# Turning the first batch's held chunks of x during its statistics

### What is the reference?

```python
pat_k = pattern @ Wk.T + bk
qry = einsum('bnld,ed->bnle', gn(x), Wq) + bq      # gn: 32 groups of 4 channels, over the image
weight = softmax(einsum('kd,bnld->bnlk', pat_k, qry) / sqrt(128))
out = x + einsum('bnlk,kd->bnld', weight, pattern)  # x: (8, 200, 288, 128) float32
```

### What was edited?

The 30 groups of the first batch's ten held chunks are all turned before the first mean product, into the ten places of x_sb, and their logits read them there. The steps 0 to 29 then turn nothing. The first load into each place of the ring waits for the logits of the chunk that lay there. The statistics of the second batch begin their pairs at other steps during the first batch (the same last step).

```diff
--- before.py
+++ after.py
@@ -26,6 +26,11 @@
 EPS = 1e-5
 RING = 3
 BANKS = 2
+
+
+TURNED_AHEAD = HELD * GROUP_CHUNK
+STATS_FROM_FIRST = (0, 36, 61, 85, 110, 134)
+RING_READ_LEAD = 3
 LOWEST = -3.0e38
 
 TURN_LAG = 3
@@ -47,7 +52,7 @@
     assert C == P and K == P
     tokens = H * W_
     assert tokens == P * CHUNKS * CHUNK_T
-    assert SLABS == 2 * SLAB_BUFS
+    assert SLABS == 2 * SLAB_BUFS and XBUFS == HELD
     CW = C // NG
     W1 = C + 1
     inv_sqrt_d = float(C) ** -0.5
@@ -156,6 +161,13 @@
             cols = slice(k % GROUP_CHUNK * TILES * C, (k % GROUP_CHUNK + 1) * TILES * C)
             return chunk_place(b, k // GROUP_CHUNK)[:, cols]
 
+        def x_columns(g):
+
+            if g < TURNED_AHEAD:
+                a, i = divmod(g, GROUP_CHUNK)
+                return x_sb[:, a, i * TILES * P:(i + 1) * TILES * P]
+            return xT_sb[:, g % RING, :]
+
         def tile(ap, buf, t, width=P, step=P):
             return ap[:, buf, t * step:t * step + width]
 
@@ -183,8 +195,6 @@
                     wait_pair(0, (j - SLAB_BUFS) // 2)
                 for i in range(SLAB_CHUNKS):
                     load_piece(0, j, i)
-            for i in range(XBUFS):
-                load_again(i)
             for j in range(HELD_FROM - SLAB_BUFS):
                 wait_pair(0, (j + SLAB_BUFS) // 2)
                 for i in range(SLAB_CHUNKS):
@@ -212,8 +222,17 @@
                     wait_pair(b + 1, (j - SLAB_BUFS) // 2)
                 load_piece(to, j % SLABS, i)
 
+            def load_first(i):
+
+                wait_group(sp, logits_ready, i * GROUP_CHUNK + GROUP_CHUNK - 1)
+                load_again(i)
+
+            for i in range(RING_READ_LEAD):
+                load_first(i)
             for w in range(B * CHUNKS):
                 b, a = divmod(w, CHUNKS)
+                if w + RING_READ_LEAD < XBUFS:
+                    load_first(w + RING_READ_LEAD)
                 wait_stored(w)
                 refill(w)
                 load_ahead(b, a)
@@ -268,9 +287,10 @@
                 act.dma_start(dst, src).then_inc(consts_loaded, 16)
 
             def evacuate_x(g):
-                wait_group(act, logits_ready, g - RING)
+                if g >= TURNED_AHEAD:
+                    wait_group(act, logits_ready, g - RING)
                 act.wait_ge(x_turned, g + 1)
-                act.activation(xT_sb[:, g % RING, :], xT_ps[:, g % BANKS, 0:TILES * P],
+                act.activation(x_columns(g), xT_ps[:, g % BANKS, 0:TILES * P],
                                ACT.Copy).then_inc(x_cols, 1)
 
             def scale(g):
@@ -293,8 +313,10 @@
                 act.dma_start(out_chunks[b * CHUNKS + input_chunk(a)],
                               chunk_place(b, a)).then_inc(out_stored[w % STORES], 16)
 
+            for g in range(TURNED_AHEAD):
+                evacuate_x(g)
             for s in range(G + STORE_LAG):
-                if s < G:
+                if TURNED_AHEAD <= s < G:
                     evacuate_x(s)
                 if s >= STORE_LAG and (s - STORE_LAG) % GROUP_CHUNK == GROUP_CHUNK - 1:
                     store((s - STORE_LAG) // GROUP_CHUNK)
@@ -389,10 +411,11 @@
 
             def stats_due(b, k):
 
-                if b + 1 >= B or k >= STATS_FROM[PAIRS]:
+                begin = STATS_FROM if b else STATS_FROM_FIRST
+                if b + 1 >= B or k >= begin[PAIRS]:
                     return []
-                p = max(i for i in range(PAIRS) if STATS_FROM[i] <= k)
-                at, span = k - STATS_FROM[p], STATS_FROM[p + 1] - STATS_FROM[p]
+                p = max(i for i in range(PAIRS) if begin[i] <= k)
+                at, span = k - begin[p], begin[p + 1] - begin[p]
                 return [(p, group) for group in range(NG * at // span, NG * (at + 1) // span)]
 
             for p in range(PAIRS):
@@ -492,7 +515,7 @@
                     bias_product(b)
                 pe.wait_ge(x_cols, g + 1)
                 for t in range(TILES):
-                    last = pe.matmul(tile(logit_ps, g % BANKS, t), tile(xT_sb, g % RING, t), M_sb[:, b % 2, :],
+                    last = pe.matmul(tile(logit_ps, g % BANKS, t), x_columns(g)[:, t * P:(t + 1) * P], M_sb[:, b % 2, :],
                                      start=True, stop=True)
                 last.then_inc(logits_ready, 1)
 
@@ -511,12 +534,17 @@
                                      start=True, stop=True)
                 last.then_inc(mixed, 1)
 
+            for g in range(TURNED_AHEAD):
+                if g % (SLAB_CHUNKS * GROUP_CHUNK) == 0:
+                    j = HELD_FROM + g // (SLAB_CHUNKS * GROUP_CHUNK)
+                    pe.wait_ge(slab_loaded[j % SLAB_BUFS], 16 * SLAB_CHUNKS * (j // SLAB_BUFS + 1))
+                turn_x(g)
             mean_product(0)
             moment_products(0)
             bias_product(0)
             pe.wait_ge(norm_dve, NORM_DVE)
             for s in range(G + MIX_LAG):
-                if s < G:
+                if TURNED_AHEAD <= s < G:
                     turn_x(s)
                 if 0 <= s - 1 < G:
                     logits(s - 1)
```

### Where does the old version spend its time?

One profiled execution on the slowest core, in us unless ns is written; L12 is line 12 of the kernel. 1 busy time (PEld: TensorE's weight loads), 2 busy tenths in 40 slices (PEclk: granted clock), 3 DMA queues, 4 the chain that ended last, 5 costly groups with the idle time before them and its releaser, 6 DMA issues.

```text
span 2512.5 us, 72695 instructions
## 1 busy us (share of the span) xinstructions
PE 2410.4 (96%) x21672; PEld 2407.3 (96%) x21672; DVE 2223.6 (88%) x10958; ACT 2086.8 (83%) x6001; POOL 1227.1 (49%) x1241
## 2 busy tenths in 40 slices
PE   0499999999999999999999999999999999999998
PEld 0499999999999999999999999999999999999998
DVE  6899998999989998999989999899998999877776
ACT  0288888888888888888888888888888888888887
POOL 0154545545555555455455454554555545545454
PEclk9999999999999999999999999999999999999999
DMA  9868886788868888688876888768886787534563
GB/s 391 340 232 296 307 288 245 252 299 299 295 223 275 296 299 294 214 286 299 296 274 222 302 297 292 258 240 298 305 289 233 265 297 270 199 134 171 190 208 125
DMA packets 162383, 665.52 MB, mean 265 GB/s; under 512 B 18256, under 2 KB 18640, under 8 KB 162000
## 3 DMA queue, kind: packets, MB, share of 16 engines
q1 hardware_dynamic: 103680, 424.72, 49.8%
q10 hardware_dynamic: 58320, 236.15, 24.5%
HBM read 424.87 MB, written 235.93 MB: 263 GB/s over the span
## 4 chain that ended last, share of the span: by engine, by line
PE 95%; DMA 2%; DVE 1%; SPq 1%; issue 0%; ACT 0%; POOLq 0%; POOL 0%; DVEq 0%; ACTq 0%
PE logit_ps L495 32%; PE mix_ps L510 32%; PE turn_ps L503 16%; PE xT_ps L478 16%; DMA slab<-in_x_dram 2%; DVE stats L326 1%; SPq L166 1%; PE logit_ps L459 0%; ACT y_sb L280 0%; PE logit_ps L466 0%; POOLq L62 0%; PE logit_ps L453 0%; POOL x_sb L260 0%; DVE logit_ps L372 0%; DVE shift_sb L379 0%
## 5 line engine op out<-in xcount | busy, mean ns | idle before, releaser
L260 POOL TENSOR_TENSOR x_sb<-x_sb,y_sb 128x384 f32<-128x384 f32 x960 | 962.4, 1003 | 917.0 <-ACT y_sb L280 916.4
L372 DVE CUSTOM_DVE_ANT_0 logit_ps<-logit_ps,bias_sb 128x128 f32<-128x128 f32 x3600 | 953.6, 321 | 216.4 <-PE logit_ps L495 198.7
L280 ACT ACTIVATE y_sb<-mix_ps,rsum 128x128 f32<-128x128 f32 x3600 | 1058.3, 365 | 41.4 <-DVE rsum L388 9.2
L495 PE MATMUL logit_ps<-M_sb,xT_sb 128*128 128x128 f32 x7200 | 1002.8, 275 | 1.8 <-DVE shift_sb L379 1.7
L510 PE MATMUL mix_ps<-pat_aug,prob_sb 128*128 128x129 f32 x7200 | 1001.2, 275 | 0.8 <-ACT prob_sb L287 0.8
L495 PEld LDWEIGHTS logit_ps<-M_sb,xT_sb 128*128 128x128 f32 x7200 | 899.7, 192 | 2.6 <-DVE shift_sb L379 2.2
L510 PEld LDWEIGHTS mix_ps<-pat_aug,prob_sb 128*128 128x128 f32 x7200 | 898.4, 192 | 1.4 <-issue 0.8
L273 ACT ACTIVATE xT_sb<-xT_ps 128x384 f32<-128x384 f32 x1200 | 588.5, 490 | 373.2 <-PE xT_ps L478 351.2
L379 DVE TENSOR_TENSOR shift_sb<-logit_ps,top 128x384 f32<-128x384 f32 x1200 | 656.0, 547 | 28.6 <-DVE top L372 0.9
L326 DVE BATCH_NORM_STATS2 stats<-slab 128x6 f32<-128x360 f32 x1280 | 662.0, 529 | 5.9 <-DMA slab<-in_x_dram 5.9
L287 ACT ACTIVATE prob_sb<-turn_ps 128x384 f32<-128x384 f32 x1200 | 599.7, 500 | 3.2 <-PE turn_ps L503 3.2
(11 more groups left out here) (43 smaller groups left out, 72.4 us busy)
## 6 DMA issues: line engine op xcount, KB each, us to landing
slab<-in_x_dram SPq DMA_DIRECT2D x400, 576.0 KB, 6.5
x_sb<-in_x_dram SPq DMA_DIRECT2D x320, 576.0 KB, 4.9
out_dram<-x_sb ACTq DMA_DIRECT2D x320, 576.0 KB, 4.7
out_dram<-slab ACTq DMA_DIRECT2D x80, 576.0 KB, 3.1
Wk_sb<-in_L_conv_Wk_dram ACTq DMA_DIRECT2D x1, 64.0 KB, 4.3
pat_aug<-in_L_conv_pattern_dram ACTq DMA_DIRECT2D x1, 64.0 KB, 5.5
Wq_sb<-in_L_conv_Wq_dram ACTq DMA_DIRECT2D x1, 64.0 KB, 6.7
bq_sb<-in_L_conv_bq_dram ACTq DMA_DIRECT2D x1, 0.5 KB, 8.6
```

The source lines that it names most:

```text
L260: pool.tensor_tensor(group_columns(g), group_columns(g), y_sb[:, g % RING, :], ALU.add).then_inc(added, 1)
L280: last = act.activation(tile(y_sb, g % RING, t), tile(mix_ps, g % BANKS, t, C, W1), ACT.Copy, scale=rsum[:, g % RING, t:t + 1])
L372: last = dve.tensor_tensor_reduce(own, own, bias_sb[:, :], 1.0, LOWEST, ALU.add, ALU.max, top[:, g % RING, t:t + 1])
L495: last = pe.matmul(tile(logit_ps, g % BANKS, t), tile(xT_sb, g % RING, t), M_sb[:, b % 2, :], start=True, stop=True)
```

### What were the times without the change?

| what | value |
|---|---|
| time, median of 3 runs | 2516.33 us (2515.49 to 2516.51) |
| the profiled execution's own time | 2514.35 us |
| its span | 2512.5 us |
| busy, TensorE / VectorE / ScalarE / GpSimd | 2410.4 / 2223.6 / 2086.8 / 1227.1 us |
| from 60 to 80 us: TensorE, ScalarE, VectorE busy | 0.00, 0.00, 19.40 us |
| from 60 to 80 us: loads | 413 GB/s |
| ten loads of x into the ring, issued | from 64.27 us, for 11.16 us |

### What was predicted before the run?

The prediction took TensorE to bound the kernel after the first stretch, at some 2.00 us a step. Gains of 5 us at the start and 6.5 us in pace took 2516.3 to 2505 us; range 2501 to 2510 in 8 cases of 10.

### What happened to the run time?

About level: a run takes 0.45% less time than it did.

The kernel changed takes 2504.82 us (median of 5 runs, 2504.49 to 2504.97), the kernel before 2516.33 us (2515.22 to 2516.51 beside them): 11.5 us less, a ratio of 0.9955 with a 95% interval of 0.9944 to 0.9967. The forecast was 2505 us. The sum came out; two of its terms did not, and their errors offset each other.

A forecast was written before the change was run, and what follows sets the result against it.

The forecast's parts named there:

- That turning ahead costs nothing: Beside the first batch's statistics: 30 groups turned from near 69 us, at most some 23 us, ending near 92 us; nearly free.
- That the turns go one group at a time and hold up the statistics' chain by 26 us: Turns at some 1.6 us each end near 117 us; statistics' chain waits for TensorE; about 2531 us; slower given 0.03.
- The pace of the steps without a turn: Steps 4 to 30: 1.75 us a step with waits between engines, gaining 26 x 0.25 = 6.5 us.
- The start: Third group's logits: near 101.2 us instead of 106.24 us, without the turns and with slabs 14 us earlier; 5 us gained.
- That the later loads of x cost nothing: First steps: the later loads of x have some 25 steps to land and cost nothing.

### Why was the prediction right, and which of its terms were not?

The reciprocal of each group on VectorE is a mark that both kernels have. Compared are two executions in which the first batch's statistics end at nearly the same point (VectorE's sum of the means, right behind them, begins at 91.52 and at 91.44 us): one of the kernel before that took 2516.62 us, and one of the kernel changed that took 2504.90 us.

| reciprocal of | before | changed | gained so far |
|---|---|---|---|
| the third group | 116.69 us | 112.51 us | 4.2 us |
| the 26th group | 162.60 us | 150.87 us | 11.7 us |
| the 31st group | 172.58 us | 160.85 us | 11.7 us |

**Main cause: 7.5 of the 11.7 us are the pace of the first steps.** TensorE bounds the steps (2.00 us each before), and 0.33 us of each was the turn of x. With the turns done beforehand, 23 steps took 38.36 us in place of 45.91 us. With only six groups turned ahead, and all else as changed, the 23 steps took 45.73 us and the kernel 2511.78 us: 7.0 us of the gain gone. The remaining 4.2 us come before the third group. Against another execution of the kernel before, which took 2514.35 us and whose statistics ended 0.8 us sooner, the pace gives the same 7.5 us and the start 1.9 us: the part at the start differs between executions, the pace does not.

- *That turning ahead costs nothing*, since TensorE and ScalarE are idle during the statistics: right. The 30 turns ran from 70.28 to 88.63 us, the statistics to 91.41 us. I had allowed for 92 us at the speed of an engine that had been idle (1.54 us for two groups); the clock rose on the way (six groups in 4.16 us at first, two in 0.93 us from 74.69 us on).
- *That the turns go one group at a time and hold up the statistics' chain by 26 us* was the way to a slower kernel. It did not happen: a pair of groups took 1.13 us, transposes beside copies.
- *The pace of the steps without a turn, "with the waits between engines I take 1.75 us": 26 steps at 0.25 us, 6.5 us.* Mis-sized: the steps took 1.668 us, 0.33 us less each, so 7.5 us over 23 of them. TensorE sets this: its own parts come to 1.67 us (0.67 us of logits, 0.67 of mix and 0.33 of turned logits), and from 109 to 152 us it waited for nothing, so the allowance for waits between the engines was not needed. VectorE just keeps up, with 1.68 us a step where each holds a statistics instruction. With the statistics spaced as before, some steps held two and took 2.11 us, and the same 23 steps took 39.51 us: VectorE has little to spare, and the new spacing is worth about 1.15 us of pace. The time of that kernel, 2505.34 us, was only 0.5 us longer, as its start was 0.74 us earlier in the execution traced.
- *The start: without the turn, its copy and VectorE's wait for a slab, the third group's logits "near 101.2 us: 5 us".* Mis-sized: they began at 103.26 us, and the third group came 4.2 us earlier. The earlier slabs did take the wait away, and the order of the loads counts by itself: with that order alone in the kernel before, it took 2513.26 us, 3.1 us less. What the sum left out is TensorE's clock. The turns had brought it to the upper of its two levels (1.2 and 2.4 GHz); it fell to the lower, 0.50, in the idle stretch behind them and stayed there from 91 to 108 us. With 58 transposes put into this stretch, whose results nobody reads, the clock stayed at 1.00: the third logits began at 101.65 us, close to the point forecast, the third group came 7.0 us earlier than in the kernel before, and the kernel took 2502.10 us: the low clock costs 2.7 us.
- *That the later loads of x cost nothing*: right. After the change no load is waited for in the first 30 steps, and from the 27th group on the steps take 2.00 us.

So 5 + 6.5 had the same sum as 4.2 + 7.5. The pace was taken too slow by about as much as the start was taken too early. That the total came within 0.2 us of the forecast is luck; the time alone would have confirmed both terms.

Of the clock, the Trainium skill ("TensorE: Matmul & The Clock Gate", "What's actually happening") names two states, 1.2 GHz by default and 2.4 GHz when activity has released it. The traces agree: short stretches read 0.50 or 1.00, and values between (as 0.76 or 0.86) only where a change falls into them. The same page of the Trainium skill ("TensorE: Matmul & The Clock Gate", "Seeing it yourself") warns that recorded clock events can be unreliable. In this case the start of a trace misleads: in the kernel before, 100 to 102 us read 1.00, but six logits took 1.65 us, as at 0.50 in the kernel changed (TensorE's stretch and its timeline, kernel before):

```profile
100.00:102.00 2.00, 2.00 (x10) 1.00 1.03 417
```

```profile
100.54 1.65 PE L495 MATMUL logit_ps<-M_sb,xT_sb 128*128 128x128 f32 x6
```

What stays open: the first loads are issued from 0.74 us in each of three executions of the kernel before, but the first statistics begin at 19.25, 20.27 and 21.16 us. The traces show that this shifts what lies behind it, not what causes it. Nor is it shown why TensorE's clock was back only at 108 us with 30 groups turned ahead, and by 103.45 us with six.

### What carries over to other kernels?

Work that an engine bounds can be moved into a stretch where that engine waits for data, even at no saving of work; price it by the engine that will bound the steps afterwards, and see whether the next one has room. Look at what the moved loads let through as well: here the order in one queue was worth 3.1 us by itself. And look at TensorE's clock between the moved work and the main loop: here it fell in 4 us of idle time, and that took back 2.7 us.

### What did the runs show of the hardware that was not expected?

- A wait can be paid twice when TensorE sits behind it. In one execution of the kernel before, 1.86 us of VectorE's wait for a slab let TensorE idle for 2.34 us; the granted clock fell within 106 to 108 us, and about 1.4 us more went on matmuls at 0.50. In another, TensorE idled for 1.73 us there and kept its clock (0.94 us for the six logits behind it).
- TensorE worked from 99.83 us on with gaps of at most half a microsecond and was granted the full clock only at 108 us; with 58 added transposes in the 10 us before, it kept its full clock.
- In these traces the clock column shows 1.00 until the first recorded change. Lengths of matmuls tell the level before that: 1.65 us for six logits at the lower, 0.94 us or less at the upper.
